# The output product behind the second projection, the fills' banks planned anew, and a re-ordered transition from causal to grouped attention

## The edit

In each slot TensorE now makes the second half of the projections before the output product, not behind it, and turns the next weights before both. All fills of a slot have new banks; weights have banks 5 to 7. VectorE lays the probabilities one stage earlier against its other work.

The order of the items changes: the first four are the two sequences of half 0 for groups 0 and 1, then the same groups for half 1, so half 1 is first read in slot 4 and not in slot 2. The weights of group 1 are turned in slots 0 and 1, three fills each. The layernorms of half 1 lie among VectorE's work of slots 0 and 1, and its four roundings in slots 2 and 3, two each. The roundings of half 0 are spread over causal steps 13 to 16, one each; they lay two by two in steps 14 and 15. The ternary sublayer's second half moves from in front of the causal steps into steps 0 and 1, with the layernorm and the projections that follow it. The laid probabilities and the rounding of half 1 get tiles of their own. ScalarE, GpSimd and the loads follow the new order; `turn_weight` and `take_weight` are called with new names and are otherwise as before.

```diff
-C_SPLIT = {2: "x", 3: "q", 4: "k", 5: "v"}
-OUT_STEP, QUANT_STEP = 10, 13
+C_SPLIT = {3: "x", 4: "q", 5: "k", 6: "v"}
+OUT_STEP, QUANT_STEP = 10, 12
+QUANTISED = {13: 0, 14: 1, 15: 2, 16: 3}
 SQUARE = ("q", "k", "v", "out")
 
 
-WEIGHTS, ADD, HEADS_T, OUT, SCORES = 0, 2, 3, 6, 8
-FILL_BANKS = (5, 6, 4, 7, 4, 5, 6, 7, 4, 5, 6, 7)
+ADD, HEADS_T, OUT, SCORES = 0, 1, 4, 6
+FILL_BANKS = (4, 7, 5, 6, 7, 4, 5, 6, 7, 4)
+W_BANKS = (5, 6, 7)
 W_FILLS = 6
...
+ITEM_ORDER = [(0, 0), (0, 1), (1, 0), (1, 1), (0, 2), (0, 3), (1, 2), (1, 3)]
+ITEM_ORDER += [(g, s) for g in range(2, G) for s in range(B)]
+FIRST_SLOT = {g: ITEM_ORDER.index((g, 0)) for g in range(G)}
+HEAD_SLOTS = {1: (0, 0, 0, 1, 1, 1), 2: (6, 6, 6, 7, 7, 7), 3: (9, 9, 11, 11, 8, 8)}
+HEAD_SLOTS.update({g: tuple(B * (g - 1) + 1 + w // 2 for w in range(6)) for g in range(4, G)})
+OUT_SLOTS = {0: 2, 1: 3, 2: 10}
+OUT_SLOTS.update({g: B * g for g in range(3, G)})
+W_PLAN = {}
+for g in range(1, G):
+    for w in range(6):
+        W_PLAN.setdefault(HEAD_SLOTS[g][w], []).append((g, w))
+for g in range(G):
+    W_PLAN.setdefault(OUT_SLOTS[g], []).extend([(g, 6), (g, 7)])
+HI_ORDER = [(0, w) for w in range(4)] + [at for n in sorted(W_PLAN) for at in W_PLAN[n] if at[1] not in (4, 5)]
...
+            self.g, self.s = ITEM_ORDER[n]
...
+    for i, (g, w) in enumerate(o.weights):
+        f.plan(W_BANKS[i], ("W", g, w))
+    if o.projects:
+        f.plan(2, ("proj", o.n, 2))
+        f.plan(3, ("proj", o.n, 3))
+    if o.outputs:
+        fill(ADD)
     if o.n == 0:
         f.plan(4, ("Yc", 1, 0))
...
-    if o.n == 1:
-        f.plan(5, ("xT", "Q", 1, 0))
-        f.plan(6, ("xT", "Q", 1, 1))
+    if o.n == 2:
+        f.plan(4, ("xT", "Q", 1, 0))
+        f.plan(7, ("xT", "Q", 1, 1))
...
-        y16 = [c.work[:, b:b + 2, :].bitcast(BF16) for b in base]
-        e16 = [c.work[:, b + 2:b + 4, :].bitcast(BF16) for b in base]
+        y16 = [w[:, 0:2, :].bitcast(BF16) for w in (c.work[:, 0:4, :], c.quant)]
+        e16 = [w[:, 2:4, :].bitcast(BF16) for w in (c.work[:, 0:4, :], c.quant)]
...
-                        if t == 0 and o.n in (0, 2):
-                            pe.wait_ge(split_kind, 2 * o.n + KIND_ORDER.index(kind) + 1)
+                        if t == 0 and o.n in (0, 4):
+                            pe.wait_ge(split_kind, o.n + KIND_ORDER.index(kind) + 1)
...
-                    if t == 0 and o.s == 0:
+                    if t == 0 and o.n == FIRST_SLOT[o.g]:
...
                 def visit(o):
                     if o.projects:
                         project_item(o, 0)
+                    if o.weights:
+                        next_weights(o)
+                    if o.projects:
+                        project_item(o, 1)
+                    if o.outputs:
+                        output_item(o)
                     if o.n == 0:
                         heads_out(1)
-                    if o.weights:
-                        next_weights(o)
-                    if o.outputs:
-                        output_item(o)
-                    if o.projects:
-                        project_item(o, 1)
                     if o.scores:
                         turn_item_heads(o)
-                    if o.n == 1:
+                    if o.n == 2:
...
-                ternary(1)
                 for i in range(STEPS + 1):
                     if i + 1 < STEPS:
                         score(i + 1, 0)
@@ -1010,6 +1027,10 @@
                         turn_probs(i, 0)
                     if i + 1 < STEPS:
                         score(i + 1, 1)
+                    if i == 0:
+                        ternary_in(1)
+                    if i == 1:
+                        ternary_out(1)
...
+                        lay_item_probs(o, 0)
                         invert_sums(o, 1)
                     if o.weights:
                         next_weights(o)
                     if o.turns:
-                        lay_item_probs(o, 0)
+                        lay_item_probs(o, 1)
                     if o.outputs:
                         add_item(o)
-                    if o.turns:
-                        lay_item_probs(o, 1)
+                    if o.n == 1:
+                        normalise("Q1", 1, x[1], xn[1], None)
+                        take_moments("Q2", 1, xn[1])
                     if o.projects:
                         normalise_item(o)
+                    if o.n == 0:
+                        add("Yc", 1)
+                        take_moments("Q1", 1, x[1])
                     if o.n == 1:
-                        for m in range(len(KINDS)):
-                            quantise(1, m)
+                        normalise("Q2", 1, xn[1], twice[1], normed[1])
+                    if o.n in (2, 3):
+                        quantise(1, 2 * o.n - 4)
+                        quantise(1, 2 * o.n - 3)
...
-                ternary_tail(1)
-                layernorm_x("C", 1)
                 for i in range(STEPS + 1):
+                    if i == OUT_STEP + 2:
+                        normalise("Q2", 0, xn[0], twice[0], normed[0])
                     if 0 <= i - 1 < STEPS:
                         take_probs(i - 1, 1)
                     if i + 1 < STEPS:
@@ -1814,20 +1840,16 @@
                     if i == OUT_STEP + 1:
                         normalise("Q1", 0, x[0], xn[0], None)
                         take_moments("Q2", 0, xn[0])
-                    if i == OUT_STEP + 2:
-                        normalise("Q2", 0, xn[0], twice[0], normed[0])
+                    if i == 1:
+                        ternary_tail(1)
+                        take_moments("C", 1, x[1])
+                    if i == 2:
+                        normalise("C", 1, x[1], xn[1], normed[1])
                     for w in FIRST_STEPS.get(i, ()):
-                        take_weight(("first", w), w, 0)
-                    if i == QUANT_STEP + 1:
-                        quantise(0, 0)
-                        quantise(0, 1)
-                    if i == QUANT_STEP + 2:
-                        quantise(0, 2)
-                        quantise(0, 3)
+                        take_weight(("W", 0, w), w, 0)
+                    if i in QUANTISED:
+                        quantise(0, QUANTISED[i])
                 take_heads(STEPS - 1)
-                add("Yc", 1)
-                layernorm("Q1", 1, x[1], xn[1], None)
-                layernorm("Q2", 1, xn[1], twice[1], normed[1])
...
+                visit(SLOTS[0])
                 root_of("Q1", 1)
                 root_of("Q2", 1)
-                for o in SLOTS[0:2]:
+                visit(SLOTS[1])
+                for o in SLOTS[2:4]:
                     visit(o)
-                for n in range(len(KINDS)):
-                    split(1, n)
-                for o in SLOTS[2:ITEMS]:
+                    split(1, 2 * o.n - 4)
+                    split(1, 2 * o.n - 3)
+                for o in SLOTS[4:ITEMS]:
...
+        c.laid = sb("laid", P, 2048)
+        c.probs_laid = c.laid[:].rearrange("p (k j n) -> p k j n", k=2, j=BLOCKS)
```

More of the change, by code:

```diff
@@ L178 @@
 KIND_ORDER = (0, 2, 3, 1)
+ITEM_ORDER = [(0, 0), (0, 1), (1, 0), (1, 1), (0, 2), (0, 3), (1, 2), (1, 3)]
[12 more added lines that the diff above has]
+HI_ORDER = [(0, w) for w in range(4)] + [at for n in sorted(W_PLAN) for at in W_PLAN[n] if at[1] not in (4, 5)]
 class Slot:
     def __init__(self, n):
-        self.n, self.g, self.s = n, n // B, n % B
+        self.n = n
         self.projects = n < ITEMS
-        self.weights = n < ITEMS and (self.s == 0 or n < ITEMS - B)
+        self.weights = W_PLAN.get(n, ())
         self.scores = 1 <= n <= ITEMS
@@ L192, in __init__ @@
         self.outputs = 4 <= n
-        self.group_of_average, self.seq_of_average = divmod(n - 3, B)
-        self.group_of_output, self.seq_of_output = divmod(n - 4, B)
+        if self.projects:
+            self.g, self.s = ITEM_ORDER[n]
+        if self.averages:
+            self.group_of_average = ITEM_ORDER[n - 3][0]
+        if self.outputs:
+            self.group_of_output, self.seq_of_output = ITEM_ORDER[n - 4]
         self.par = n % 2
 SLOTS = [Slot(n) for n in range(ITEMS + 4)]
[L201 to L205, removed]
 def plan_slot(f, o):
@@ L337, in plan_front @@
     take(*[("S", 0, n) for n in range(HG)])
-    for n, name in enumerate((("xT", "T", 1, 0), ("xT", "T", 1, 1), ("Yt", 1, 0), ("Yt", 1, 1))):
-        f.plan(4 + n, name)
     turns = 0
@@ L355, in plan_front @@
         for h in range(2):
+            if h == 1 and i == 0:
+                turn(("xT", "T", 1, 0), ("xT", "T", 1, 1))
+            if h == 1 and i == 1:
+                turn(("Yt", 1, 0), ("Yt", 1, 1))
             if h == 1 and i in C_SPLIT:
@@ L363, in plan_front @@
             if h == 0 and i in FIRST_STEPS:
-                turn(*[("first", w) for w in FIRST_STEPS[i]])
+                turn(*[("W", 0, w) for w in FIRST_STEPS[i]])
         if i < STEPS:
@@ L534, in _ @@
                 for w in range(W_FILLS):
```

(64 more changed lines are left out.)

20 lines of the change are left out of this document (4 added, 16 removed).

## The program it belongs to

```python
# causal attention
qkv = einsum('bsd,od->bso', ln(x), w_project)
att = softmax(where(causal, -1e9, q @ k.T / sqrt(16)))
x = x + einsum('bsd,od->bso', att @ v, w_out)
# grouped attention; _fp8(y, s): y / s clamped and rounded to fp8
ln_out = ln(x, ln_w, ln_b)
q, qx, k, v = (_fp8(ln_out, in_scale) * in_scale @ w.T * w_scale for each kind)
kx, vx = split(cond @ w_kv_x.T)
q, qx, k, kx = (ln over the head's 128, each with its weight and bias)
core = softmax(q @ k.T / sqrt(128)) @ v          # per sequence and group
xout = softmax(qx @ kx.T / sqrt(128)) @ vx
x = x + _fp8(concat(core, xout), proj_smooth) @ wproj.T * scale
```

## The kernel as it stood

| what | value |
|---|---|
| median of 3 runs | 1041.68 us (1039.64 to 1043.27) |
| the profiled execution: its own time, its span | 1039.22 us, 1037.4 us |
| TensorE busy over the span | 916.7 us (88%), 5254 matmuls |
| VectorE, ScalarE, GpSimd busy | 722.1 us (70%), 565.1 us (54%), 149.4 us (14%) |
| mean granted TensorE clock, as a part of full speed | 0.951 |

### Its profile

One profiled execution on the slowest core, in us unless ns is written; L12 is line 12 of the kernel. 1 busy time (PEld: TensorE's weight loads), 2 busy tenths in 40 slices (PEclk: granted clock), 3 DMA queues, 4 the chain that ended last, 5 costly groups with the idle time before them and its releaser, 6 DMA issues.

```text
span 1037.4 us, 15820 instructions
## 1 busy us (share of the span) xinstructions
PE 916.7 (88%) x5254; PEld 688.3 (66%) x5254; DVE 722.1 (70%) x1549; ACT 565.1 (54%) x2101; POOL 149.4 (14%) x194
## 2 busy tenths in 40 slices
PE   6989896999866599999999999999999989689896
PEld 3647664666545478778778787787787777555443
DVE  4664545567774678888878878787878776685553
ACT  4452233545443577777767767677776766431311
POOL 2001202000032321212121212121111111000000
PEclk9999998899888699999999999999999999789997
DMA  6010000000100033242332331422422432210000
GB/s 209 1 45 17 0 1 1 2 1 1 42 1 21 1 94 90 57 122 55 75 108 69 95 91 48 115 66 72 113 66 58 149 96 65 59 40 1 11 10 21
DMA packets 64083, 56.80 MB, mean 55 GB/s; under 512 B 11201, under 2 KB 62978, under 8 KB 64002
## 3 DMA queue, kind: packets, MB, share of 16 engines
q1 hardware_dynamic: 63904, 55.76, 20.0%
q10 hardware_dynamic: 98, 0.03, 0.0%
HBM read 21.15 MB, written 1.05 MB: 21 GB/s over the span
## 4 chain that ended last, share of the span: by engine, by line
PE 48%; DVE 15%; ACT 7%; issue 2%; POOL 0%; DVEq 0%; ACTq 0%
PE ps L856 10%; PE ps L815 7%; PE ps L884 7%; PE ps L869 7%; PE ps L934 5%; PE ps L843 4%; ACT group_probs L1233 4%; PE ps L830 3%; DVE group_cat L116 3%; DVE group_cat_y L115 2%; DVE score_bias L1622 2%; PE ps L778 1%; DVE front_work L1574 1%; DVE group_cat_e L114 1%; DVE group_cat_e L113 1%
## 5 line engine op out<-in xcount | busy, mean ns | idle before, releaser
L1233 ACT ACTIVATE group_probs<-ps,score_bias 128x256 f32<-128x256 f32 x256 | 117.4, 484 | 58.0 <-DVE score_bias L1622 58.0
L815 PE MATMUL ps<-group_w_hi,xq 128*128 128x256 f32 (+1 forms) x512 | 132.1, 298 | 17.0 <-POOL xq L1941 9.8
L1190 ACT ACTIVATE group_squares<-ps 128x128 f32<-128x128 f32 x384 | 103.8, 297 | 72.8 <-PE ps L815 62.6
L1622 DVE TENSOR_REDUCE score_bias<-ps 128x2 f32<-128x512 f32 x128 | 88.2, 691 | 71.7 <-PE ps L869 71.7
L815 PE MATMUL ps<-group_w_lo,xq 128*128 128x256 f32 (+1 forms) x512 | 124.8, 285 | 0.0
L869 PE MATMUL ps<-group_kT,group_qT 128*128 128x256 f32 x512 | 119.2, 387 | 2.3 <-ACT group_qT L1199 2.3
L869 PEld LDWEIGHTS ps<-group_kT,group_qT 128*128 128x128 f32 x512 | 99.5, 195 | 29.4 <-issue 16.9
L856 PE MATMUL ps<-group_probsT,group_values 128*128 128x512 f32 x256 | 116.1, 596 | 0.0
L815 PEld LDWEIGHTS ps<-group_w_hi,xq 128*128 128x128 f32 x512 | 101.0, 197 | 19.6 <-DVE group_heads L1608 7.6
L815 PEld LDWEIGHTS ps<-group_w_lo,xq 128*128 128x128 f32 x512 | 101.4, 198 | 0.8
L884 PE MATMUL ps<-group_wp_hi,group_cat 128*128 128x256 f32 x256 | 69.3, 306 | 33.7 <-DVE group_cat L116 33.7
(11 more groups left out here) (253 smaller groups left out, 1783.2 us busy)
## 6 DMA issues: line engine op xcount, KB each, us to landing
group_probsT<-second SPq DMA_DIRECT2D x512, 64.0 KB, 2.1
group_raw_p<-in_L_xattn_wproj_dram SPq DMA_DIRECT2D x16, 256.0 KB, 3.4
group_raw_w<-in_L_xattn_wq_dram SPq DMA_DIRECT2D x8, 256.0 KB, 3.0
group_raw_w<-in_L_xattn_wqx_dram SPq DMA_DIRECT2D x8, 256.0 KB, 3.1
group_raw_w<-in_L_xattn_w_kv_x_dram SPq DMA_DIRECT2D x16, 128.0 KB, 3.3
x_all<-in_x_dram SPq DMA_DIRECT2D x2, 512.0 KB, 6.1
front_work<-in_ctx_dram SPq DMA_DIRECT2D x1, 1024.0 KB, 6.4
group_raw_w<-in_L_xattn_wk_dram SPq DMA_DIRECT2D x8, 128.0 KB, 3.1
```

Of the source, the lines that this page charges most:

```text
L815: last = pe.matmul(c.ps[:, bank, at:at + width], x_, w[:, k, col:col + width], start=k == 0 and m == 0, stop=k == KD - 1 and m == 1)
L1190: act.activation(c.squares[:, t, 3 * i + h, :], c.ps[:, bank, h * HD:(h + 1) * HD], ACT.Square, accum_out=c.head_sum[:, t, 3 * i + h:3 * i ...
L1233: last = act.activation(c.probs[:, side, h, t, :], c.ps[:, fills.bank(name), t * S:(t + 1) * S], ACT.Exp, bias=c.score_bias[:, i:i + 1], a ...
L1622: v.tensor_reduce(c.score_bias[:, i:i + 2], c.ps[:, bank, :].rearrange("p (t n) -> p t n", n=S), AX.X, ALU.max, negate=True).then_inc(nega ...
```

## Forecast, written ahead of the run

The prediction took a serial chain through VectorE and GpSimd to bound the transition and TensorE the steady slots; 20 + 8 + 14 = 42 us off 1041.7 gave 1000 us, range 976 to 1022 us.

## Timing with the edit

The kernel now needs 3.7% less time.

The changed kernel takes 1001.97 us, the median of four runs (1000.25 to 1003.69), against 1040.66 us for the kernel before, timed beside it: a ratio of 0.963, 95% interval 0.9596 to 0.9664. The profiled execution spans 999.9 us.

What follows compares the result with a forecast made beforehand.

Steps and rivals of the forecast that it cites:

- the steady slots: Every steady slot: second projection fills TensorE's wait for rounded averages; 14 of 24.8 us back, some returning as VectorE or ScalarE waits.
- the two places: The transition, 300 to 380 us, forecast to give 20 + 8 us, and every steady slot, together 14 us.
- The transition: From 300 to 380 us: half 1, needed two slots later, returns 20 of 27.3 us idle; fuller clock gives 8.
- what would stay: Transition: the idle time beyond 20 of 27.3 us stays, as slots 2 and 3 carry VectorE's roundings beside normal work.
- The clock's part: Transition: clock was 0.83 and 0.70 against 1.00 in the steady stretch; fewer gaps return 8 of 12.6 us.
- a risk: Steady slots: later add holds bank 4 by 1.5 us in 28 slots (+42), giving 1056 us; chance of slower 0.07.
- The ternary move: Ternary sublayer's second half, moved into the causal steps: counted as worth nothing in the sum.

## Afterwards

### Why the total was right and two of its terms were not

**The main cause of the gain.** Two things. The first is the product behind the second projection half, with the banks planned for it: it takes TensorE's wait for the rounded averages out of every steady slot. With VectorE's old order in both, the kernel took 995.8 us with the product's new place and the new banks, and 1024.2 us with the old place and the old banks, 28 us more. In the traces 20.1 us of this lie in slots 7 to 30 of grouped attention (401.8 against 421.9) and 7.1 us in slots 0 to 6 (120.0 against 127.1). VectorE's new order, a part of the change too, seems to take some of it back; against the changed kernel's 1002.0 us all three are worth 22 us. The second is the re-ordered transition. The rest of the gain is about 15 us (1039.5 us for the kernel before, timed beside that run, to 1024.2), and the order of the items is most of it: with the items group by group again, and all else as changed, the kernel took 1014.5 us, 12.5 more, and its projections stood 11.4 us for the subtractions of half 1. What the other parts of the change give to these 15 us is not told apart.

**The total.** Forecast were 1000 us, 42 us less than before; measured 1002.0 us, 38.7 less. By stretches of the trace (37.5 us between the profiled spans) it came together otherwise: slots 0 to 3 gave 14.6 us where 28 were forecast, the steady slots 14.3 where 14 were, and 8.6 us came from where nothing was forecast, 5.4 ahead of slot 0 and 3.2 behind the start of slot 31. So the two places were right, and that the total came out near is luck: 13.4 us too much in one term, 8.6 us from outside the sum.

**The transition, 28 us forecast (20 of idle time, 8 of clock).** The mechanism was right, the size was not. Slots 0 to 3 went from 82.7 to 68.1 us, 14.6 less. TensorE's idle time in them fell from 23.3 to 12.2 us, 11.1 where 20 were forecast (23.3 of the forecast's 27.3 us of idle time lie in these slots, the rest just ahead of them). Slots 2 and 3 still take 20.0 and 21.4 us with TensorE busy for 15.7 and 16.9. The forecast put what would stay down to the roundings in VectorE's line there. They do lie there, two in a row for 5.9 us in each of the slots (344.4 to 350.3 and 363.7 to 369.5 us), but that they are what holds the slots is not shown: of the 12.1 us for which TensorE is listed as waiting in slots 0 to 3, 11.6 are waits for ScalarE, and with the score maxima ahead of the roundings slots 2 and 3 took 19.9 and 21.9 us, no less. That kernel was 8.4 us slower, as slot 4 then waited for the subtractions. The clock's part was put too high as well. The granted clock rose from 0.79 to 0.91 in these slots, but TensorE's busy time in them fell only from 59.4 to 55.9 us, 3.5 where 8 were forecast. The forecast's own reckoning, busy time by the missing clock in the stretches from 300 to 340 and 340 to 380 us, gives 12.6 us before and 33.58 x 0.04 + 33.34 x 0.13 = 5.7 us after, 6.9 back, but those stretches hold more work after the change (413 matmuls against 302). Slots 0 to 3 also turn one more pair of output weights than before (16 matmuls, 2.6 us, against 8, 1.1 us).

**The steady slots, 14 us forecast out of 24.8 us of waits.** Slots 4 to 30 became 14.3 us shorter, and the product left the list of waits. But the reason given for taking only part of the waits, that VectorE and ScalarE get less time for a slot, does not hold, so the agreement is luck. TensorE had nearly the whole to gain: with VectorE's old order put back alone, slots 7 to 30 took 401.8 us against 421.3 in the kernel before, 19.5 us less, where 21.0 us of waits for the rounded averages had stood; the list of waits between 421 and 830 us was empty, and the kernel took 995.8 us. What came back as waits came with VectorE's re-ordering in this very change, which puts the add behind both layings of probabilities; the second average then waits for it, 3.3 us in 8 waits, and a slot took 17.00 us against 16.74, 6.3 us in 24 slots. The whole times of these two kernels overlap (ratios 0.9547 to 0.9627 and 0.9596 to 0.9664), so this rests on the slots, and on one trace with the old order: in three more kernels with the new order a slot took 16.89 to 17.04 us, so by these traces the price of the re-ordering lies between 3.5 and 7.1 us.

**The banks.** The forecast priced the product's place and gave the bank plan no price, except for a risk: that the add, released later, holds bank 4 against the average. That mechanism is real, and here small (the 3.3 us above). With the old banks the turned heads, one fill behind the product, meet it: 46.0 us of waits in 23 slots, and 1067.1 us in all. With the new banks and the product in its old place the first average waited for the turned heads in bank 7, 14.2 us, beside the old 17.4 us for the rounded averages, and the time was 1042.9 us. With VectorE's new order either of the two undone alone makes a steady slot longer than before (18.38 us with the product back, 18.88 with the banks back, 17.55 before). But with both undone and that order it is 18.74 us, so VectorE's order has a share in these lengths. From 18.74 us the new banks alone take 0.36 us, the product's move alone takes nothing, and both together take 1.74 us: the product's move needs the banks. The product moved in the old banks with VectorE's old order was not tried. The Trainium skill, "PSUM — Partial Sum Buffer", section "PSUM bank collisions raise a hardware error", has the rule to guard PSUM by bank and quadrant, by bank in the simple form. This plan does the simple form; whether a finer guard would shorten these waits no run here shows.

**The ternary move, worth nothing in the forecast.** This step missed in the trace: the first projections start 5.4 us earlier. With the ternary half put back in front of the causal steps the first projections started at 307.4 us, 6.0 us later than in the changed kernel, and the median was 1008.35 us against 1002.0. In all eight traces with the move they start between 301.3 and 304.4 us, in the two without it at 306.8 and 307.4. The intervals of the two ratios overlap (0.9646 to 0.9719 and 0.9596 to 0.9664), so its worth at the end is somewhere between nothing and some 10 us.

**The end, not in the sum.** From slot 31 on the kernel takes 3.2 us less (173.7 to 170.5); no run takes that part alone. A part of it can be chance: in two kernels that differ from the changed one only in the place of VectorE's score maxima or of the ternary half this stretch took 172.5 and 170.9 us.

### What to carry to other kernels

Where buffers are handed out by a fixed plan, an order of work and its buffers are one change: the order decides who follows whom in a bank, so price a reorder with the drain that then lies between two fills, and measure the two together: here the changed kernel without the product's move was as slow as the kernel before (1042.9 us), and without the new banks slower (1067.1). A wait that stands in every turn of a pipeline whose bound engine is otherwise full can be had nearly in whole if other work of that engine fits into it (here 19.5 of 21.0 us); look then which part of the same change gives some of it back, and undo that part alone. A serial chain that is put among other work is not gone: here 11.1 of 23.3 us of idle time went, where 20 were forecast.

### What the runs showed of the hardware

VectorE's masking step of a rounding (1024 bf16 elements in each partition) has two lengths. By the rows of that line, before (L1574) and after (L1594), each with the shortest, median and longest in ns:

```profile
L1574 DVE TENSOR_SCALAR front_work<-front_work x8: 427/2219/2221, 287.7 to 353.2; 128x1024 uint16<-128x1024 uint16 x8
```

```profile
L1594 DVE TENSOR_SCALAR front_work<-front_work x4: 427/427/428, 283.4 to 300.5; 128x1024 uint16<-128x1024 uint16 x4
L1594 DVE TENSOR_SCALAR front_quant<-front_quant x4: 427/1328/2230, 344.9 to 366.1; 128x1024 uint16<-128x1024 uint16 x4
```

The long ones are those beside a subtraction of GpSimd. In the timelines of VectorE and of GpSimd after the change, GpSimd's runs from 346.57 to 348.81 us and VectorE's ends just behind it, at 349.09:

```profile
346.86 2.23 DVE L1594 TENSOR_SCALAR front_quant<-front_quant 128x1024 uint16<-128x1024 uint16 x1
```

```profile
346.57 2.24 POOL L1963 TENSOR_TENSOR xq<-front_quant 128x1024 fp32r<-128x1024 bf16 x1 [5.51 <-DVE front_quant L1596]
```

Two roundings in a row make the second meet the first one's subtraction, at 2.23 - 0.43 = 1.8 us. The change spreads half 0's one to a causal step, and none of its four is long any more. The Trainium skill, "SBUF — State Buffer", section "SBUF: two separate sides", says that VectorE, in a mode that uses two ports or with both inputs in SBUF, and GpSimd share a pair of ports under an exclusive lock, so that the later one stands until the first is done. By that rule the trace agrees, 2.23 us beside GpSimd's 2.24 against 0.43 us alone. Not every VectorE instruction beside a subtraction is long: a copy out of PSUM (L1578) took 0.68 us at 286.43 us, inside the subtraction from 285.07 to 287.20 us, and 0.66 to 0.69 us in all its 32 executions.
